# Sigmoid from its own table set for the second receptance of a two-layer RWKV block

### What is the reference?

```python
sa, ca, ga, sb, cb, gb = ...                     # from silu(c) @ wmod
x = x + ga * attention_and_first_ffn(layernorm(x) * (1 + ca) + sa)
h = layernorm(x) * (1 + cb) + sb                 # the fourth and last layer norm
prev = shift_by_one_token(h)
r = sigmoid((mu_r * h + (1 - mu_r) * prev) @ W_r.T)      # the receptance
k = (mu_k * h + (1 - mu_k) * prev) @ W_k.T
x = x + gb * (r * (square(relu(k)) @ W_v.T))     # 16 x 256 x 128, float32
```

### Which lines change?

Receptance of the second feed-forward is computed by one Sigmoid that reads the product out of PSUM. Its table set is loaded on ScalarE right after rn4(1), the last Exp that is left. The clamp on VectorE and the Exp and Ln of ScalarE go, twice each, with their tiles and semaphores. On ScalarE tk4(1) now stands ahead of kr4(0).

```diff
--- before.py
+++ after.py
@@ -33,6 +33,7 @@
 
 MOD_ORDER = (0, 1, 3, 4, 2, 5)
 ACT_SILU, ACT_LN_EXP = "silu_and_others", "natural_log_exp_and_others"
+ACT_SIGMOID = "sigmoid_and_others"
 
 
 def build(nc, x, vecs, mats, wmod, out):
@@ -77,8 +78,8 @@
         RC, ER, LR, RS = (feat(n) for n in ("RC", "ER", "LR", "RS"))
         N3, TM, MK, TR, MR, X2G = (feat(n) for n in ("N3", "TM", "MK", "TR", "MR", "X2G"))
         FC, EF, LF, RF, RFF, X3 = (feat(n) for n in ("FC", "EF", "LF", "RF", "RFF", "X3"))
-        N4, TK4, MK4, R2C, E2, L2, R2, KR4, KS4, T4, X4 = (
-            feat(n) for n in "N4 TK4 MK4 R2C E2 L2 R2 KR4 KS4 T4 X4".split())
+        N4, TK4, MK4, R2, KR4, KS4, T4, X4 = (
+            feat(n) for n in "N4 TK4 MK4 R2 KR4 KS4 T4 X4".split())
         KR, KS = sb("KR", NB, KT, L), sb("KS", NB, KT, L)
 
         bank = [{n: ctx.enter_context(nc.psum_tensor(f"bank_{n}{b}", [D, 2, L], F32)) for n in "ABCD"}
@@ -127,10 +128,10 @@
         s = sems("s", "vec x0 x1 mat0 mat1 mat2 mod_in1 mod_rest store")
         t = sems("t", "mod modc later xc v1 y v2 k v r den x2c x2 v3 kf0 kf1 rf f x3c v4 r2 k2 f2")
         a = sems("a", "silu decay sq1 ln1 rn1 sq2 ln2 rn2 h0 m2 m1 b2 a2 xe rc er lr rs ld rd sq3 ln3 rn3 tm tr"
-                      " kr0 kr1 ks3 fc ef lf rf sq4 ln4 rn4 tk4 kr4 e2 l2 r2 wk")
+                      " kr0 kr1 ks3 fc ef lf rf sq4 ln4 rn4 tk4 kr4 r2 wk")
         d = sems("d", "ones consts pads unmix u_guard w_row gmix mod1 modc xm z h0p n1 h1 gate_parts mod2 gates"
                       " wo_stats wo_mv wo_c o zeta mx bv q p qv num numr vr rat n3 mk mr x2g"
-                      " ks0 ks1 ks2 rff x3 n4 h4 mk4 ks4 r2c t4 x4")
+                      " ks0 ks1 ks2 rff x3 n4 h4 mk4 ks4 t4 x4")
         g = sems("g", "ident center wv wr W_r")
 
         block = ctx.enter_context(nc.Block())
@@ -387,11 +388,10 @@
             rc, fc = above_floor(RC, recept, "r", "rc"), above_floor(FC, rf_psum, "rf", "fc")
             er, lr, rs = exp_above_floor(ER, RC, "rc", "er"), log(LR, ER, "er", "lr"), inverse(RS, LR, "lr", "rs")
             ef, lf, rfs = exp_above_floor(EF, FC, "fc", "ef"), log(LF, EF, "ef", "lf"), inverse(RF, LF, "lf", "rf")
-            l2, r2s = log(L2, E2, "e2", "l2"), inverse(R2, L2, "l2", "r2")
-
-            def e2(b):
-                act.wait_ge(d["r2c"], b + 1)
-                ac(E2[:, b, :], R2C[:, b, :], ACT.Exp, scale=-1.0).then_inc(a["e2"], 1)
+
+            def r2s(b):
+                act.wait_ge(t["r2"], b + 1)
+                ac(R2[:, b, :], r2_psum(b), ACT.Sigmoid).then_inc(a["r2"], 1)
 
             def ld(b):
                 act.wait_ge(t["den"], b + 1)
@@ -437,7 +437,9 @@
             b2(1), xe(1), ld(0), rd(0), a2(1), er(1), lr(1), rs(1), sq3(0), ld(1), rd(1), ln3(0), rn3(0), tm(0)
             sq3(1), tr(0), ln3(1), rn3(1), kr(0, 0), tm(1), fc(0), tr(1), ef(0), lf(0), kr(0, 1), kr(1, 0), ks3(0)
             kr(1, 1), fc(1), rfs(0), ef(1), ks3(1), lf(1), rfs(1), sq4(0), ln4(0), rn4(0), sq4(1), tk4(0), ln4(1)
-            rn4(1), kr4(0), tk4(1), e2(0), l2(0), r2s(0), e2(1), kr4(1), l2(1), r2s(1)
+            rn4(1)
+            act.preload_act_table_set(ACT_SIGMOID)
+            tk4(1), kr4(0), r2s(0), kr4(1), r2s(1)
 
         @block.gpsimd
         def _(pool):
@@ -630,10 +632,6 @@
                 dve.wait_ge(a["tk4"], b + 1)
                 ve.scalar_tensor_tensor(out=MK4[:, b, :], in0=now(H4, b), scalar=v("mu_k"), in1=TK4[:, b, :],
                                         op0=ALU.mult, op1=ALU.add).then_inc(d["mk4"], 1)
-
-            def r2c(b):
-                dve.wait_ge(t["r2"], b + 1)
-                ve.tensor_scalar(R2C[:, b, :], r2_psum(b), FLOOR, None, ALU.max).then_inc(d["r2c"], 1)
 
             def ks4(b):
                 dve.wait_ge(a["kr4"], b + 1)
@@ -671,7 +669,7 @@
             n1(0), h1(0), mod2_columns(), n1(1), h1(1), o(0), zeta(0), mx(0), o(1), zeta(1), bv(0), q(0), p(0), qv(0)
             mx(1), num(0), vr(0), numr(0), bv(1), rat(0), q(1), p(1), qv(1), vr(1), num(1), numr(1), rat(1), n3(0)
             x2g(0), mk(0), x2g(1), mr(0), n3(1), ks(0, 0), mk(1), ks(0, 1), mr(1), ks(0, 2), ks(1, 0), ks(1, 1)
-            ks(1, 2), rff(0), x3(0), rff(1), x3(1), n4(0), h4(0), mk4(0), n4(1), h4(1), r2c(0), ks4(0), mk4(1), r2c(1)
+            ks(1, 2), rff(0), x3(0), rff(1), x3(1), n4(0), h4(0), mk4(0), n4(1), h4(1), ks4(0), mk4(1)
             t4(0), x4(0), ks4(1), t4(1), x4(1)
 
 
```

### What does the profiler show before the change?

One profiled execution on the slowest core, in us unless ns is written; L12 is line 12 of the kernel. 1 busy time (PEld: TensorE's weight loads), 2 busy tenths in 40 slices (PEclk: granted clock), 3 DMA queues, 4 the chain that ended last, 5 costly groups with the idle time before them and its releaser, 6 DMA issues.

```text
span 47.7 us, 625 instructions; the slowest of 8 cores (46.4 to 47.7 us)
## 1 busy us (share of the span) xinstructions
PE 40.2 (84%) x172; PEld 31.0 (65%) x172; DVE 30.6 (64%) x96; ACT 34.2 (72%) x82; POOL 3.6 (8%) x13
## 2 busy tenths in 40 slices
PE   1999999999999999999996999999986597782300
PEld 1999798847888868587883885888552282742000
DVE  2133009896999999969987668385607456976520
ACT  0689154999925999999959799999923775998000
POOL 3400000492400000000000000000000000000000
PEclk9999999999999999999999999999999999999999
DMA  0369789720000000000000000000000000000302
GB/s 0 117 169 106 115 194 286 315 111 21 0 0 0 0 7 0 14 0 0 0 0 0 7 0 0 0 0 0 0 0 0 0 0 0 0 0 0 110 6 104
DMA packets 1443, 2.01 MB, mean 42 GB/s; under 512 B 288, under 2 KB 1056, under 8 KB 1440
## 3 DMA queue, kind: packets, MB, share of 16 engines
q1 hardware_dynamic: 1152, 1.84, 14.8%
q10 hardware_dynamic: 288, 0.14, 1.4%
HBM read 1.71 MB, written 0.26 MB: 41 GB/s over the span
## 4 chain that ended last, share of the span: by engine, by line
PE 47%; ACT 30%; DVE 14%; issue 4%; DVEq 0%
PE bank_C L157 8%; PE bank_A L263 6%; ACT LV L297 6%; PE bank_B L188 5%; ACT RN L297 4%; PE bank_D L251 4%; PE bank_B L251 4%; PE bank_A L165 4%; ACT M L297 3%; ACT SQ L297 2%; ACT TK L297 2%; DVE T L645 2%; DVE N L622 2%; PE bank_C L256 2%; DVE H L626 2%
## 5 line engine op out<-in xcount | busy, mean ns | idle before, releaser
L188 PE MATMUL bank_B<-SQ,mean_of 128*128 128x256 f32 x12 | 4.1, 422 | 0.9 <-ACT SQ L297 0.8
L157 PE MATMUL bank_C<-mean_of 128*128 128x128 f32 x16 | 3.8, 431 | 1.1 <-DVE mean_of L652 1.1
L297 ACT ACTIVATE LV<-bank_B,eps 128x256 f32<-128x256 f32 x6 | 2.8, 468 | 2.0 <-PE bank_B L188 1.9
L263 PE MATMUL bank_A<-KS,mat 128*128 128x256 f32 x16 | 4.2, 384 | 0.0
L157 PEld LDWEIGHTS bank_C<-mean_of 128*128 128x128 f32 x16 | 3.5, 330 | 1.1 <-DVE mean_of L652 1.1
L297 ACT ACTIVATE RN<-LV 128x256 f32<-128x256 f32 x8 | 3.3, 416 | 0.3
L263 PEld LDWEIGHTS bank_A<-KS,mat 128*128 128x128 f32 x16 | 3.0, 190 | 0.7 <-issue 0.3
L188 PEld LDWEIGHTS bank_B<-SQ,mean_of 128*128 128x128 f32 x12 | 1.9, 196 | 2.2 <-ACT SQ L297 2.1
L608 DVE TENSOR_TENSOR KS<-KR 128x256 f32<-128x256 f32 x6 | 2.5, 422 | 1.0 <-ACT KR L297 0.8
L430 ACT ACT_TABLE_LOAD x1 | 1.3, 1283 | 1.7 <-PEq L707 1.7
L613 DVE SCALAR_TENSOR_TENSOR RFF<-bank_A,gates,RF 128x256 f32<-128x256 f32 x2 | 1.0, 484 | 2.2 <-PE bank_A L263 2.2
(11 more groups left out here) (153 smaller groups left out, 110.7 us busy)
## 6 DMA issues: line engine op xcount, KB each, us to landing
mat<-mats SPq DMA_DIRECT2D x1, 448.0 KB, 8.5
mat<-mats SPq DMA_DIRECT2D x1, 384.0 KB, 7.7
X<-x SPq DMA_DIRECT2D x2, 128.0 KB, 2.8
wmod_s<-wmod SPq DMA_DIRECT2D x1, 256.0 KB, 7.8
out<-X SPq DMA_DIRECT2D x2, 128.0 KB, 1.7
mat<-mats SPq DMA_DIRECT2D x1, 192.0 KB, 7.2
wmod_s<-wmod ACTq DMA_DIRECT2D x1, 128.0 KB, 3.5
vec<-vecs ACTq DMA_DIRECT2D x1, 7.5 KB, 2.4
```

Source lines behind the costliest of these rows:

```text
L157: mm(bank[b][into][:, 0, 0:D], mean_of[:, :], mean_of[:, :], start=True, stop=True)
L188: mm(into(b), mean_of[:, :], SQ[n][:, b, :], start=True, stop=True).then_inc(t[count], 1)
L263: ins = mm(f_psum(b), w("ffn_wv", j), KS[:, b, j, :], start=j == 0, stop=j == KT - 1)
L297: return nc.scalar.activation(out_t, source, func, **kw)
```

### How long did it take before?

| what | value |
| --- | --- |
| time, median of 3 runs | 49.44 us (49.39 to 49.61) |
| the profiled execution's own time | 49.52 us |
| its span, slowest core (all cores) | 47.7 us (46.4 to 47.7) |
| busy PE / PE weight load / DVE / ACT | 40.2 / 31.0 / 30.6 / 34.2 us |
| granted TensorE clock, slowest core | 1.000 |
| chain that ended last, by engine | PE 47%, ACT 30%, DVE 14%, issue 4% |
| last stage, 39.86 to 41.60 us: DVE / ACT busy | 1.68 / 1.19 of 1.74 us |
| last stage, 41.60 to 43.87 us: DVE / ACT busy | 1.89 / 2.17 of 2.27 us |

### Faster or slower?

Slower: a run takes 1.6% more time than it did.

| | before | changed |
| --- | --- | --- |
| time, median | 49.5 us (49.39 to 49.61, 4 runs) | 50.23 us (50.18 to 50.41, 4 runs) |
| ratio, 95% interval | | 1.0157 (1.0132 to 1.0183) |
| the profiled execution's own time | 49.52 us | 50.2 us |
| its span, slowest core (all cores) | 47.7 us (46.4 to 47.7) | 48.4 us (47.5 to 48.4) |
| busy PE / PE weight load / DVE / ACT | 40.2 / 31.0 / 30.6 / 34.2 us | 40.5 / 30.8 / 29.8 / 33.7 us |

What follows compares the result with a forecast made beforehand. It took one last-stage chain through three engines as the bound; the late load and relu moved the square of sequence 1 from 43.40 to 44.05 us, 0.65 us plus 0.1 for edges: 50.1 us, range 49.75 to 50.5.

Steps and rivals of the forecast that it cites:

- the chain it named: Last stage: mix, key product, relu, square, f2, gate and addition of sequence 1 set the end, through three engines.
- a sum of 0.65 us: Last stage: square of sequence 1 starts near 44.05 us instead of 43.40, and all behind it is as before.
- one edge: Edges between steps in the last stage: 0.1 us more if steps don't overlap there.
- Both paths to the square of sequence 1: VectorE: relu of sequence 1 ends at 44.0 us; f2(0), gate and addition of sequence 0 leave VectorE free near 44.0.
- the first: Last stage: one chain over sequence 1 sets the end; most of the removed ScalarE steps stood beside it.

### Why was the prediction right, but for the chain it named?

Main cause: the table load stands in the last stage, where ScalarE has no free stretch of 1.28 us (its longest idle time there was 0.50 us), and the relu of sequence 0 was put behind it and behind the mix of sequence 1. The relu began 1.73 us behind the end of the last layer norm's Exp instead of 0.50, and what waits for it came late. From the end of that Exp to the end of the last addition 5.76 us became 6.49. The load makes 0.38 of it, the swap of the two ScalarE steps 0.40, and the removal of clamp, Exp, Ln and Exp gives 0.05 back. The four kernels with and without load and swap measured 5.71 (neither), 6.09 (load), 6.12 (swap) and 6.49 us (both), so with the orders of the other engines as they are the two costs add up. In the two without the load an Exp stood in the Sigmoid's place.

- The forecast was 50.1 us, from a sum of 0.65 us with up to 0.1 more. Measured were 50.23 us, 0.73 more than before, and a ratio of 1.0157 (1.0132 to 1.0183). The term that was short is one edge: the forecast let the gate of sequence 0 begin as the product f2(0) ended, and it began 0.11 us later (43.19 against 42.38 + 0.70 us). That makes the 0.07 us by which the square of sequence 1 came later than forecast.
- The load was to begin at the end of the last Exp and to take 1.28 us. It did, to 0.02 us. So it covers the wait for the normalised tile of sequence 1 (0.94 us), and 0.37 us stand out beyond it; the forecast had 0.38.
- The relu of sequence 0 was to end near 42.0 us on the time scale of the trace before, the mix of sequence 1 on VectorE to begin near 42.4, and the square of sequence 1 near 44.05 instead of 43.40. Moved to that scale (by 0.07 us) they came at 41.94, 42.31 and 44.12. The forecast read from VectorE's fixed order that the square of sequence 0 stands in front of the mix of sequence 1, and it did.
- Both paths to the square of sequence 1 were forecast to arrive together: one over its own key product and relu, one over the product f2(0), the gate and the addition of sequence 0. They did, within 0.1 us, and the second was last: with the square of sequence 1 put ahead of the gate and the addition of sequence 0 the stretch took 6.41 us instead of 6.49.
- The step that failed is the first: that one chain over sequence 1 (mix, key, relu, square) set the end before, with most of the removed ScalarE steps beside it. The chain of waits before ran through Exp, Ln and Exp of sequence 0 to its gate at 42.54 us, then its addition, then the square of sequence 1, behind them in VectorE's order. The relu of sequence 1 had ended at 43.23 us, and the square began at 43.40, so by the forecast's chain the removal alone would have gained up to 0.17 us. With the steps removed and no load the stretch shrank by 0.05 us and the kernel took 49.43 us. The miss cost little, because the product f2(0), which the gate needs too, had ended only 0.14 us ahead of the last Exp.
- A smaller step failed too: that the key product of sequence 1 takes 0.70 us on a TensorE that waits for it. TensorE was busy with f2(0), which stands ahead of it in its order. The key product began 0.20 us after its input was there (42.72 and 42.92 us) and took 0.59 us. That it ended within 0.02 us of the forecast's 43.6, on the time scale of the trace before, is luck: the mix ahead of it ended 0.11 us early and the product itself was 0.11 us short, which made up for the 0.20 us of waiting. The mix of sequence 1 stands in no chain that ended last, neither in the changed kernel nor with the square of sequence 1 put first: both chains go over the late relu of sequence 0 and f2(0).
- That the removal is worth little is shown only where no load stands ahead of it. With a second load put into the kernel before and nothing else changed, the stretch took 6.40 us, against 6.09 with the same load, one Sigmoid and the same order: 0.31 us. The whole times, 49.90 and 49.79 us, show only 0.11 of it, within their noise. The change does save time in this stretch behind its own load; the load costs more.
- The loss comes back by order alone. With the load in place and the swapped order on ScalarE kept, but the mix of sequence 1 ahead of the square of sequence 0, its key product ahead of f2(0), and its square ahead of the gate of sequence 0, the stretch took 5.77 us and the kernel 49.48 (ratio 0.9977, 0.9955 to 0.9999). That is a shade under before, not a gain worth the name. It doesn't make the load free: the chain of waits there still runs over it, and the mix of the token before began 0.37 us later than before. What this order takes without the load was not measured. Which of the moves brings how much was tried for the last alone (0.08 us, with the other two not made).

### What carries over to other kernels?

Before a table load is put into a stage, look for what its engine did in the same stretch: a step that was ready and filled a gap there moves behind the load, and in-order queues of other engines then hold steps that have nothing to do with it. Count the late step's consumers through the written order of every engine, not only through the data: here one relu of sequence 0, ahead of which two steps were put, made the mix of sequence 1 on VectorE begin 0.97 us later, where the load stood out by 0.37 us. And price a removal twice, on the kernel as it is and on the kernel with the new load in it: one step in place of three ScalarE steps and a clamp shortened the last stretch by 0.05 us and by 0.31 us.

### What did the runs show of the hardware?

- Loads of three different table sets, and of the set that was already loaded, all took 1.28 us. The ScalarE instruction behind the late load began 0.01 to 0.02 us after it in every trace with one, and the load began 0.02 us after the instruction ahead of it. TensorE and VectorE went on meanwhile: the changed kernel's n4(1) and h4(1) began at 39.81 and 40.27 us and a product of TensorE at 40.74, all under the load from 39.80 to 41.08.
- The Trainium skill, "ScalarE: Activation LUTs", section "What ACT_TABLE_LOAD costs", gives about 1283 ns for the load itself, and this case's traces agree. It adds about 1380 ns of drain to every switch. No such time stands around the late loads here, with gaps of 0.02 us at most, so the measurement decides: a load written by hand took 1.28 us of ScalarE's time.
- Sigmoid from PSUM took 0.37 to 0.38 us, and an Exp with the same input and output in its place 0.36 to 0.38 us. By the Trainium skill, "ScalarE activation tables: per-element evaluation and per-set limits", section "What a function is on this engine", an instruction costs the same whichever table it reads, and these rows agree.
